# Windowed attention in two layers: the last three steps reordered, the last output product, residual and store in two parts

### What does this kernel compute?

```python
x = x + _L0_conv_ref(_gn(x), ...)   # layer A: roll by -3, mask, roll back
x = x + _L1_conv_ref(_gn(x), ...)   # layer B: relative bias
# x is (64, 56, 56, 128) f32, windows of 7x7 = 49 tokens, 4 heads of 32 channels
def _layer(x):
    xw = window_partition(x)                       # (64 windows of an image, 49, 128)
    q, k, v = split(xw @ qkv_w + qkv_b)
    attn = softmax(q @ k^T * scale + mask_or_bias)
    out = (attn @ v) @ proj_w + proj_b
    return window_reverse(out)
```

### What was edited?

In the last three places only: VectorE adds the residuals of steps 125 and 126 after the sums of its place instead of before them; the second half of the probabilities of step 127 is multiplied by VectorE and no longer by GpSimd; TensorE makes the output products of steps 125 and 126 before the transposes of their place, that of step 126 into `k_bank`, with five products of 128x128 by 128 columns ahead of it, whose result nobody reads; one half of the attention output of step 127 is copied by VectorE and the other by ScalarE; and the last output product, its residual and its store are made in two parts, of 4 and of 3 rows. Everything up to there is as it was.

```diff
--- before.py
+++ after.py
@@ -53,6 +53,9 @@
 BIAS_STEPS = 14
 WARM = (9, 3, 8)
 STEPS = 2 * TOTAL
+LAST = STEPS - 1
+HALVES = ((0, 4), (4, WS))
+WARM_LAST = 5
 ALONE = LAG
 
 
@@ -168,7 +171,7 @@
         pt_banks = low_banks[:, 2:4, :]
         q_bank, k_bank = [ctx.enter_context(nc.psum_tensor(f"{b}_bank", [128, 512], F32)) for b in ("q", "k")]
         o_banks = ctx.enter_context(nc.psum_tensor("o_banks", [128, 2, 512], F32))
-        v_bank, y_bank = pt_banks[:, 0, :], q_bank
+        v_bank = pt_banks[:, 0, :]
         stat_cols = pt_banks[:, 1, 0:2]
         stat_col = {s: stat_cols[:, i:i + 1] for i, s in enumerate("AB")}
 
@@ -261,6 +264,7 @@
         o_done = sem("o_done")
         o_copied = sem("o_copied")
         y_done, y_taken = sem("y_done"), sem("y_taken")
+        last_probs_done = sem("last_probs_done")
 
         bn_done = sem("bn_done")
         x1_written = sem("x1_written")
@@ -323,6 +327,22 @@
         def pair_scores(of, first=0):
 
             return score_banks[:, of, first * 2 * N:PAIRS * 2 * N]
+
+        def y_bank_of(st):
+
+            return k_bank if st.n == LAST - 1 else q_bank
+
+        def weighted_probs(engine, st, half):
+
+            heads = heads_of(st, half).rearrange("p h j k -> p (h j) k")[:, :, 0:N]
+            inv = inv_sums[:, 2 * half:2 * half + 2, :]
+            inv = bass.AP(inv.tensor, inv.offset, [inv.ap[0], [1, 2 * PAIRS], [0, N]])
+            return engine.tensor_tensor(heads, heads, inv, ALU.mult)
+
+        def outputs_of(a):
+
+            src = o_banks[:, a, 0:PAIRS * N].rearrange("p (w i j) -> p w i j", i=WS, j=WS)
+            return src, o_t[:, :].rearrange("p (i w a j) -> p w a i j", w=PAIRS, a=2, j=WS)[:, :, a]
 
         def heads_of(st, half):
 
@@ -400,11 +420,13 @@
                     sp.dma_start(bias_tab[WPAD:WPAD + N, :], bias_tab[0:N, :]).then_inc(bias_in, 16)
                 if before is not None and before.stream == "B":
                     slot = before.strip % 2
-                    sp.wait_ge(y_taken, before.n + 1)
-                    sp.dma_start(out[before.strip], y_t[slot][:, :]).then_inc(y_stored[slot], 16)
+                    for part, (r0, r1) in enumerate(HALVES if before.n == LAST else ((0, WS),)):
+                        cols = slice(r0 * SIDE, r1 * SIDE)
+                        sp.wait_ge(y_taken, before.n + 1 + part)
+                        sp.dma_start(out[before.strip, :, cols], y_t[slot][:, cols]).then_inc(y_stored[slot], 16)
             walk(step)
-            for slot in range(2):
-                sp.wait_ge(y_stored[slot], TOTAL // 2 * 16)
+            sp.wait_ge(y_stored[0], TOTAL // 2 * 16)
+            sp.wait_ge(y_stored[1], (TOTAL // 2 + 1) * 16)
 
 
         @block.gpsimd
@@ -467,10 +489,7 @@
             def normalise_probs(st, half):
 
                 pool.wait_ge(sums_inverted, st.n * 2 + half + 1)
-                heads = heads_of(st, half).rearrange("p h j k -> p (h j) k")[:, :, 0:N]
-                inv = inv_sums[:, 2 * half:2 * half + 2, :]
-                inv = bass.AP(inv.tensor, inv.offset, [inv.ap[0], [1, 2 * PAIRS], [0, N]])
-                nc.gpsimd.tensor_tensor(heads, heads, inv, ALU.mult).then_inc(probs_done, 1)
+                weighted_probs(nc.gpsimd, st, half).then_inc(probs_done, 1)
 
             def statistics(phase, s, image):
                 if phase == SPREAD:
@@ -493,7 +512,8 @@
                     low_part(after)
                 if cur is not None:
                     normalise_probs(cur, 0)
-                    normalise_probs(cur, 1)
+                    if cur.n != LAST:
+                        normalise_probs(cur, 1)
 
             walk(step)
 
@@ -552,8 +572,7 @@
 
                 at_least(act, o_done, st.n + 1)
                 at_least(act, y_done, st.n)
-                src = o_banks[:, a, 0:PAIRS * N].rearrange("p (w i j) -> p w i j", i=WS, j=WS)
-                dst = o_t[:, :].rearrange("p (i w a j) -> p w a i j", w=PAIRS, a=2, j=WS)[:, :, a]
+                src, dst = outputs_of(a)
                 nc.scalar.activation(dst, src, ACT.Identity, bias=b_qkv[st.stream][:, 2:3]).then_inc(o_copied, 1)
 
             mean_copy(act, "A", 0)
@@ -583,7 +602,7 @@
                 at_phase(cur, (MEAN, VAR), stat_copy(act), order="BA")
                 if nxt is not None:
                     copy_values(nxt)
-                if prev is not None:
+                if prev is not None and prev.n != LAST:
                     take_outputs(prev, 1)
             walk(step)
 
@@ -676,7 +695,7 @@
                 s = st.stream
                 off = ring_at(st.strip)
                 at_least(dve, y_done, st.n + 1)
-                y = y_bank[:, 0:TOK].rearrange("p (i c) -> p i c", i=WS)
+                y = y_bank_of(st)[:, 0:TOK].rearrange("p (i c) -> p i c", i=WS)
                 if s == "A":
                     place = off + SHIFT * PITCH
                     nc.vector.scalar_tensor_tensor(
@@ -689,6 +708,29 @@
                         y_t[st.strip % 2][:, :].rearrange("p (i c) -> p i c", i=WS), y, b_proj[s][:, :],
                         rows(x1r, off, 0), ALU.add, ALU.add).then_inc(y_taken, 1)
 
+            def add_last_residual(st):
+
+                y_sum = y_t[st.strip % 2][:, :].rearrange("p (i c) -> p i c", i=WS)
+                source = rows(x1r, ring_at(st.strip), 0)
+                dve.wait_ge(y_stored[st.strip % 2], st.strip // 2 * 16)
+                for part, (r0, r1) in enumerate(HALVES):
+                    dve.wait_ge(y_done, st.n + 1 + part)
+                    y = (q_bank, k_bank)[part][:, r0 * SIDE:r1 * SIDE].rearrange("p (i c) -> p i c", c=SIDE)
+                    nc.vector.scalar_tensor_tensor(y_sum[:, r0:r1], y, b_proj["B"][:, :], source[:, r0:r1],
+                                                   ALU.add, ALU.add).then_inc(y_taken, 1)
+
+            def normalise_last_probs(st):
+
+                dve.wait_ge(sums_inverted, st.n * 2 + 2)
+                weighted_probs(nc.vector, st, 1).then_inc(last_probs_done, 1)
+
+            def take_last_outputs(st):
+
+                dve.wait_ge(o_done, st.n + 1)
+                dve.wait_ge(y_done, st.n)
+                src, dst = outputs_of(1)
+                nc.vector.tensor_scalar(dst, src, b_qkv["B"][:, 2:3], None, ALU.add).then_inc(o_copied, 1)
+
             def x1_stats(st):
 
                 at_least(dve, y_taken, st.n + 1)
@@ -715,7 +757,7 @@
                     row_max(cur)
                     subtract_max(cur, 0)
                     subtract_max(cur, 1)
-                if before is not None:
+                if before is not None and before.n < LAST - 2:
                     add_residual(before)
                 if cur is None and after is not None:
                     for c in EARLY_STATS[u]:
@@ -727,6 +769,14 @@
                     invert_sums(cur, 0)
                     sum_probs(cur, 1)
                     invert_sums(cur, 1)
+                    if cur.n == LAST:
+                        normalise_last_probs(cur)
+                if before is not None and LAST - 2 <= before.n < LAST:
+                    add_residual(before)
+                if prev is not None and prev.n == LAST:
+                    take_last_outputs(prev)
+                if before is not None and before.n == LAST:
+                    add_last_residual(before)
                 if nxt is not None:
                     add_table(nxt)
                 earlier = step_at(u - 3)
@@ -742,10 +792,10 @@
 
         @block.tensor
         def _(pe):
-            def warm_up(count):
+            def warm_up(count, bank=o_banks[:, 1, :]):
 
                 for _ in range(count):
-                    nc.tensor.matmul(o_banks[:, 1, 0:CH], group_avg[:, :], group_avg[:, :], start=True, stop=True)
+                    nc.tensor.matmul(bank[:, 0:CH], group_avg[:, :], group_avg[:, :], start=True, stop=True)
 
             nc.tensor.addr_align(FETCH_BLOCK, offset=PE_SLOT_START)
             pe.wait_ge(group_loaded, 16)
@@ -783,7 +833,10 @@
 
             def transpose_probs(st, half):
 
-                at_least(pe, probs_done, st.n * 2 + half + 1)
+                if st.n == LAST and half == 1:
+                    pe.wait_ge(last_probs_done, 1)
+                else:
+                    at_least(pe, probs_done, st.n * 2 + half + 1)
                 for h in range(2):
                     for pp in range(2):
                         b = h * 2 + pp
@@ -826,11 +879,15 @@
 
                 if nxt is not None:
                     at_least(pe, q_copied, nxt.n + 1)
-                else:
-                    at_least(pe, y_taken, st.n)
+                elif st.n != LAST - 1:
+                    at_least(pe, y_taken, LAST - 1 if st.n == LAST else st.n)
                 at_least(pe, o_copied, 2 * st.n + 2)
-                nc.tensor.matmul(y_bank[:, 0:TOK], w_proj[st.stream][:, :], o_t[:, :], start=True, stop=True)\
-                    .then_inc(y_done, 1)
```

(15 more changed lines are left out.)

### Where does the old version spend its time?

One profiled execution on the slowest core, in us unless ns is written; L12 is line 12 of the kernel. 1 busy time (PEld: TensorE's weight loads), 2 busy tenths in 40 slices (PEclk: granted clock), 3 DMA queues, 4 the chain that ended last, 5 costly groups with the idle time before them and its releaser, 6 DMA issues.

```text
span 710.0 us, 37903 instructions; the slowest of 8 cores (705.0 to 710.0 us)
## 1 busy us (share of the span) xinstructions
PE 688.8 (97%) x15440; PEld 601.9 (85%) x15440; DVE 650.1 (92%) x1352; ACT 644.4 (91%) x1442; POOL 572.9 (81%) x642
## 2 busy tenths in 40 slices
PE   5799999999999999999999999999999999999996
PEld 4688888888888888888888888888888888888884
DVE  4699999999999999999999999999999999999995
ACT  1599999999999999999999999999999999999994
POOL 2588898888987979888888888888898888889771
PEclk9899999999999999999999999999999999999998
DMA  8310220111111111111011011000000000011111
GB/s 227 108 33 3 51 61 15 39 50 38 44 50 38 38 51 43 38 51 49 28 55 50 27 50 54 27 15 26 27 15 26 27 14 27 26 37 37 43 43 47
DMA packets 22319, 30.67 MB, mean 43 GB/s; under 512 B 4823, under 2 KB 21000, under 8 KB 22152
## 3 DMA queue, kind: packets, MB, share of 16 engines
q1 hardware_dynamic: 21032, 27.85, 12.9%
q10 hardware_dynamic: 1120, 0.40, 0.3%
HBM read 15.36 MB, written 12.85 MB: 40 GB/s over the span
## 4 chain that ended last, share of the span: by engine, by line
PE 77%; DVE 12%; issue 3%; POOL 3%; DMA 2%; ACT 2%; ACTq 1%; SPq 0%
PE low_banks L804 13%; PE low_banks L778 12%; PE low_banks L790 12%; PE o_banks L820 11%; PE q_bank L832 10%; PE q_bank L766 5%; POOL probs L473 3%; PE q_bank L769 3%; DVE sums L702 3%; PE q_bank L767 3%; PE k_bank L767 2%; PE k_bank L766 2%; PE k_bank L769 2%; DVE neg_max L663 2%; DVE logits L671 2%
## 5 line engine op out<-in xcount | busy, mean ns | idle before, releaser
L473 POOL TENSOR_TENSOR probs<-probs,inv_sums 128x392 f32<-128x392 f32 x256 | 212.7, 852 | 104.7 <-DVE inv_sums L710 104.7
L702 DVE TENSOR_REDUCE sums<-probs 128x8 f32<-128x392 f32 x256 | 136.5, 533 | 18.3 <-ACT probs L515 13.9
L671 DVE TENSOR_TENSOR logits<-low_banks,neg_max 128x392 f32<-128x392 f32 x256 | 132.9, 561 | 4.4
L790 PE MATMUL low_banks<-ident,probs 113*113 113x113 f32 x1024 | 129.8, 266 | 4.0 <-POOL probs L473 2.6
L790 PEld LDWEIGHTS low_banks<-ident,probs 113*113 113x113 f32 x1024 | 123.4, 179 | 10.2 <-POOL probs L473 5.9
L515 ACT ACTIVATE probs<-logits 128x392 f32<-128x392 f32 x256 | 124.5, 546 | 3.2 <-DVE logits L671 2.6
L463 POOL TENSOR_TENSOR xn_lo<-xn,xn_hi 128x392 fp32r<-128x392 f32 x128 | 121.1, 946 | 5.7 <-ACT xn_hi L548 5.7
L663 DVE TENSOR_REDUCE neg_max<-low_banks 128x16 f32<-128x784 f32 x128 | 123.2, 962 | 1.5
L523 ACT COPY probs_t<-low_banks 128x392 f32<-128x392 f32 x256 | 112.3, 485 | 5.4 <-PE low_banks L790 4.9
L778 PE MATMUL low_banks<-k_pair,q_t 64*49 64x98 f32 x4096 | 115.3, 250 | 0.7 <-ACT k_pair L528 0.5
L346 POOL TENSOR_SCALAR xn<-x1r,cur_mean_B,cur_rstd_B 128x392 f32<-128x392 f32 x64 | 109.3, 1708 | 1.3 <-issue 1.3
(11 more groups left out here) (95 smaller groups left out, 1213.7 us busy)
## 6 DMA issues: line engine op xcount, KB each, us to landing
out<-y_t SPq DMA_DIRECT2D x64, 196.0 KB, 3.6
xr<-in_x SPq DMA_DIRECT2D x56, 206.5 KB, 3.5
xr<-in_x SPq DMA_DIRECT2D x8, 295.0 KB, 3.8
bias_tab<-in_bias_rev SPq DMA_DIRECT2D x49, 0.8 KB
mask_tab<-in_mask SPq DMA_DIRECT2D x1, 392.0 KB, 8.4
w_qkv_B<-in_qkv_w_B SPq DMA_DIRECT2D x1, 192.0 KB, 6.9
w_qkv_A<-in_qkv_w_A ACTq DMA_DIRECT2D x1, 192.0 KB, 6.1
group_avg<-in_group ACTq DMA_DIRECT2D x1, 64.0 KB, 3.9
```

What stands on the lines that cost most here:

```text
L473: nc.gpsimd.tensor_tensor(heads, heads, inv, ALU.mult).then_inc(probs_done, 1)
L671: nc.vector.tensor_tensor(logits[:, half], pair_scores(half).rearrange("p (j h k) -> p j h k", h=2, k=N), top, ALU.add).then_inc(shifted, 1)
L702: nc.vector.tensor_reduce(sums[:, 2 * half:2 * half + 2, :].rearrange("p h j -> p (h j)"), heads_of(st, half).rearrange("p h j k -> p (h j ...
L790: last = nc.tensor.transpose(pt_banks[0:PAIR_ROWS, half, b * 128:b * 128 + PAIR_ROWS], probs[st.n % 2][0:PAIR_ROWS, 2 * half + h, 2 * pp:2 ...
```

### How long did it take before?

| | before |
|---|---|
| time, median of 3 | 712.87 us (711.2 to 713.4) |
| the profiled execution: its time | 711.8 us |
| its span, slowest core (all cores) | 710.0 us (705.0 to 710.0) |
| busy: TensorE, VectorE, ScalarE, GpSimd | 97%, 92%, 91%, 81% |
| TensorE busy at 690 to 695, 695 to 700, 700 to 705, 705 to 710 us | 5.00, 3.36, 3.98, 1.00 us |
| granted TensorE clock in the same four stretches | 1.00, 1.00, 0.66, 0.79 |
| a VectorE tensor_tensor of 128x392 f32 (L671), mean | 561 ns |
| last residual addition on VectorE | begins at 706.98 us, takes 0.63 us |

### Faster or slower?

Change in run time: -0.36%.

| | before | after |
|---|---|---|
| time, median of 11 runs each | 712.61 us | 709.96 us |
| ratio after to before | | 0.9964, 95% interval 0.9954 to 0.9973 |
| the profiled execution: span of the slowest core (all cores) | 710.0 us (705.0 to 710.0) | 708.2 us (704.4 to 708.2) |

The account below looks back on a forecast made before the run. From about 698 us a serial chain through all engines, not TensorE, was taken to bound the kernel. Earlier attention (1.7), copies side by side (0.35) and a split last output (0.55) sum to 2.6 us: 710.3 us, range 708.8 to 712.3.

Parts of the forecast that it names:

- The sums of the last step: Last step, VectorE: with the residual of step 125 no longer ahead, the sums can begin 0.36 us earlier.
- VectorE's multiplication: Last step: VectorE finishes the second half of the probabilities at about 700.95, taking 0.56 us; GpSimd ended at 701.78.
- the output copies: After the last attention: two copies that took 0.76 us in a row run side by side, saving 0.35 us.
- the wait of attention for an output product: Before the last attention: it waited from 703.46 to 704.20 for the product of step 126, now behind it.
- The sum: Last step: 1.7 us from attention's earlier start, 0.35 from copies and 0.55 from the split output make 2.6 us.
- the start of attention: Last step: attention begins at 702.5 instead of 704.20, which is 1.7 us earlier.
- the last output in two parts: End of the kernel: parts of the last product (0.90 us) and residual (0.63) overlap and save about 0.55 us.
- the store: End of the kernel: almost nothing goes of the 2.4 us after the last addition, since a store's fixed cost stays.
- the output product: TensorE's idle time before the last transposes: the product of step 126 takes 0.67 us there.
- the transposes at full clock: TensorE, last step: 0.79 us instead of 1.91 at a low clock, running from 700.95 to about 701.8.
- The feared other way: Last step: clock falls at 699 despite warm-up products, attention slips to about 706, kernel takes 714.4 us; slower: chance 0.05.

### Why was the prediction right, and where a step of it missed?

The time was forecast as 710.3 us, faster by 2.6 us; it came out at 709.96 us, faster by 2.6 (1.9 to 3.3). A gain of over 0.3% was given a chance of 0.57; the measured 0.36% (0.27 to 0.46%) lies above that bound, but its interval reaches below it. The main causes of the gain are two, of about the same size. They are measured on the tail, from the start of the last subtractions of the maximum on VectorE to the end of the core's span: 11.97 us in the mean of the eight cores before, 9.92 after, in one profiled execution of each.

**The clock, about 1 us, and it is the warm-up products that hold it.** Before, five of eight cores fell from a granted clock of 1.00 (2.4 GHz) to 0.50 (1.2 GHz) with products of the chain still to come. On every core TensorE stands idle for 2.1 us ahead of the last transposes; three cores fell near the end of that idle time, at 2.9 to 3.3 us of the tail, and two at 4.8 us, behind the transposes. Three cores with the same idle time did not fall; their tails were 11.0 us and the others' 12.2 to 13.2. The five products alone, put into the kernel before, brought all eight to 11.0 to 11.2 us and the time to 0.9983 (0.9972 to 0.9994) of before. The changed kernel without them lost the clock on seven of eight cores, its tails grew to 11.15 us in the mean, and its time was 0.9982 (0.9971 to 0.9994) of before, which is half of the gain. Over all executions the mean granted clock of a core was 0.991 before (21 executions), 0.993 with the five products alone (9), 0.990 in the changed kernel without them (9) and 0.993 in the changed kernel (10). The Trainium skill says in "TensorE: Matmul & The Clock Gate", section "What's actually happening", that the throttled state is the array's default and that activity releases the throttle. The traces here agree in that the clock stayed up where products were put into the idle time, and in the levels, as 1.00 and 0.50 are the only ones in which a stretch settled. Activity did not bring it back on every core, though: of the three cores of before that fell first, two returned to 1.00 within the last attention, at 6.6 and 6.7 us of the tail, and the third stayed at 0.50 to the end, though its TensorE worked through the same instructions.

**A shorter chain, 1.10 us at full clock** (11.02 us on the three cores of before that kept their clock, 9.92 after). Most of it is VectorE's. The sums of the last step begin 0.31 us earlier, since a residual no longer stands in front of them (0.36 was forecast), and VectorE's multiplication ends 0.4 us before GpSimd would have ended the second one. Together the probabilities are ready 3.32 us behind the start of the tail instead of 4.01. With both put back, the tails at full clock were 10.57 us, 0.65 longer. Attention's end to the end of the output copies fell by 0.31 us, as ScalarE and VectorE copy side by side (0.35 was forecast).

**The step that missed: the wait of attention for an output product.** The sum took it that moving the output product of the last step but one (step 126) ahead of the transposes would give back the 0.74 us for which the last attention had waited for it, and counted this beside the gain of the clock. That wait was an effect of the low clock. At 1.2 GHz the transposes and the product took 1.91 and 1.54 us and the product outlasted the copy of the probabilities; at 2.4 GHz attention began 0.10 us behind that copy with the product still behind the transposes. With only the order of the two moved output products put back, and the warm-up products kept, the tails were 9.88 us against 9.92 and the time 0.9961 (0.9947 to 0.9975) of before against 0.9964. So with the clock held the move gives nothing, neither to the chain nor to the clock. It can act only where the clock is lost: in the changed kernel without the warm-up products attention began 0.1 us behind the last copy at 0.50 too. The sum came out right because the 0.74 us were really lost on the core that was read and really won back, but by another part of the change. That is luck in the choice of the core: on a core that had kept its clock there was no such wait to give back.

**The sum against that core.** On core 0 the start of attention moved by 1.77 us (1.7 forecast), attention itself became 0.11 us shorter at full clock (not in the sum), the output copies gave 0.31 us (0.35), the last output in two parts 0.10 us (0.55) and the store 0.02 us: 2.31 us in all against 2.6. Two readings of the sum were off and cost nothing. It took 0.67 us for the output product and 0.79 us for the transposes at full clock, but these were pieces of the chain of waits and not busy times, which are 0.82 and 0.95 us; the product fitted into the idle time all the same. And VectorE's multiplication took 0.65 us and not 0.56, yet the transposes ended 4.03 us behind the start of the tail, as forecast.

**The term that was mis-sized: the last output in two parts, 0.55 us forecast, 0.1 measured.** At full clock the way from the start of the last product to the end of its last residual was 1.56 us and became 1.47. The product of 4 rows takes 0.62 us where the whole took 0.90, but the two residual additions take 0.45 and 0.38 us in a row where the single one took 0.62, and so most of the overlap is given back. With the output back in one piece the tail was 10.15 us, 0.23 longer, 0.16 of it before the last residual's end and 0.07 in the store. Of the 0.16, 0.07 is that this variant's residual began 0.11 us behind its product, where the kernel before had 0.04: the chain of waits shows a wait of VectorE's sequencer for the product between the two, which the kernel before does not show there. The new code waits for the free output slot first and for the product second, the old one the other way round; no run exchanged the two.

**The store was judged rightly.** From the last addition to the end of the span it was 2.37 to 2.45 us before and 2.33 to 2.45 after, although the last store carries 84 KB and not 196. The store of 84 KB landed 1.8 us after its issue, that of 196 KB 1.9 to 2.0 us. The Trainium skill puts the fixed cost of a transfer at about 2.0 us, whatever its size, in "DMA: Bandwidth & Descriptors", section "Anatomy of one DMA — SWDGE (gpsimd) path", for transfers issued by GpSimd. The stores here are issued by SyncE; their two sizes agree that size counts little, and the whole transfer took no longer than that figure.

**The forecast read one core.** It took the low clock on core 0 as the state of the kernel. Half of the gain depends on how many cores fall in a given execution, above all on whether the slowest does. The mean gain of 2.05 us in the tails and 2.31 on core 0 (12.23 to 9.92) both lie within the interval of the measured one. The mean span of all cores fell by 1.7 us over all executions (708.0 to 706.3), less than the 2.6 us of the time; the time is that of the slowest core, and this fits if a core that has lost its clock is the slowest more often than another. The feared other way, a clock that falls in spite of the warm-up products and delays everything behind them, was seen on none of eight cores of the changed kernel. Its price was also set too high for the step it names: its own terms, added from 698.95 us, end the transposes at 704.8 and start attention at about 705.4, not 706.

### What carries over to other kernels?

At the end of a pipelined kernel, where TensorE waits on a serial chain, look at the granted clock of every core before costing its work. Here five of eight cores ran products of the last step at half speed, and a few products whose result nobody reads, in the idle time and done before the chain needs the engine, were worth about as much as shortening the chain. A wait that is read at the low clock may be gone at the high one, so a reordering must be costed at the clock that the rest of the change will bring. Cutting the last operation into parts pays only by what the parts overlap less what the parts together take longer than the whole (here 0.1 us of a hoped 0.55).

### What did the runs show of the hardware?

- The same program with the same idle time loses the clock on one core and not on another: 2.09 us of idle TensorE before the last transposes on core 0 of before and 2.10 on cores 1 and 5, yet cores 0 and 1 fell, at different products, and core 5 did not. Core 0 fell at 3.3 us of the tail, as the last transposes began, and was back at 1.00 at 6.7 us, within the last attention, while core 4, which fell at 2.9 us and had the same work, stayed at 0.50 to the end. What decided which core fell or rose is not settled.
- Five products of 128x128 by 128 columns took 1.38 us and held the clock through a further idle time of 0.79 us ahead of the transposes in the kernel before with them alone. In the changed kernel with its VectorE part undone, whose tail is 0.65 us longer, three of eight cores lost it around the start of the last output product (its first part took 1.05 to 1.09 us instead of 0.62), so these five products do not hold it under every order of the work.
- The multiplication of 128x392 f32 took 0.65 us on VectorE and 0.85 on GpSimd. The forecast had 0.56, from a tensor_tensor of that shape with one operand in PSUM. The Trainium skill's "VectorE: DVE Perf Modes", in the section "The TRN2 errata — SBUF-src ops pay a fixed extra latency per instruction", gives (N+151)/0.96 ns for an f32 add, which would make 0.57 us, an estimate. A broadcast operand alone does not explain the 0.09 us, as the 0.56 us was measured with one too. What sets the multiplication apart is that both of its operands lie in SBUF, that it writes over one of them, and that GpSimd is still at its half for the first 0.23 us of it; which of these costs the time was not tried.
